# State-space decay product: one float32 product against three exact bfloat16 products

## What was changed

The rates AT are split once into three bfloat16 parts whose sum they are (the part rounded, the rest rounded, the rest of that). The masked rows are built in bfloat16 for all three parts, 128 x 3 x 4 x 128 elements by one VectorE operation, and TensorE adds three bfloat16 products in one PSUM bank. Both triangles get a bfloat16 copy. RA keeps two buffers; the scratch tiles V now lie all in RA.

```diff
-        RA = sb("RA", [P, 2, SH, P], stack=mam)
+        RA = sb("RA", [P, 3 * SH, P], stack=mam)
+        RAP = RA[:, :, :].rearrange("p a c -> p (a c)").bitcast(BF16).rearrange("p (s r h c) -> p s r h c", s=2, r=3, h=SH)
+        ATP = XN[:, 2, :].bitcast(BF16)[:, 0:NT * 3 * SH].rearrange("p (t r h) -> p t r h", t=NT, r=3)
+        tri_le_bf, tri_gt_bf = (XN[:, 3, :].bitcast(BF16)[:, i * P:(i + 1) * P] for i in range(2))
...
@@ decay(b, c), TensorE
-                    pe.matmul(ps[:, 4 + c % 2, :], tri_gt[:, :], RA[:, c % 2, :, :].rearrange("p h c -> p (h c)"),
-                              start=True, stop=True).then_inc(em_ready, 1)
+                    for r in range(3):
+                        mm = pe.matmul(ps[:, 4 + c % 2, :], tri_gt_bf[:, :], RAP[:, c % 2, r, :, :].rearrange("p h c -> p (h c)"),
+                                       start=(r == 0), stop=(r == 2))
+                    mm.then_inc(em_ready, 1)
...
@@ VectorE
+            def split_rates():
+
+                parts = [ATP[:, :, r, :] for r in range(3)]
+                rest = V[0]
+                dve.tensor_copy(tri_le_bf[:, :], tri_le[:, :]).then_inc(at_parts, 1)
+                dve.tensor_copy(tri_gt_bf[:, :], tri_gt[:, :]).then_inc(at_parts, 1)
+                dve.wait_ge(dt_step, 14)
+                dve.tensor_copy(parts[0], AT[:, :, :]).then_inc(at_parts, 1)
+                dve.wait_ge(at_parts, 3)
+                dve.tensor_tensor(rest, AT[:, :, :], parts[0], ALU.subtract).then_inc(at_parts, 1)
+                dve.wait_ge(at_parts, 4)
+                dve.tensor_copy(parts[1], rest).then_inc(at_parts, 1)
+                dve.wait_ge(at_parts, 5)
+                dve.tensor_tensor(parts[2], rest, parts[1], ALU.subtract).then_inc(at_parts, 1)
+                dve.wait_ge(at_parts, 6)
+
             def mamba():
                 time_steps()
+                split_rates()
...
                 def decay_rows(b, c):
 
                     dve.wait_ge(em_ready, b * TB + c + 1)
-                    dve.tensor_tensor(RA[:, c % 2, :, :], tri_le[:, :].unsqueeze(1).to_broadcast([P, SH, P]),
-                                      AT[:, ds(b * TB + c, 1), :].rearrange("p a h -> p (a h)").unsqueeze(2).to_broadcast([P, SH, P]),
+                    dve.tensor_tensor(RAP[:, c % 2, :, :, :].rearrange("p r h c -> p (r h) c"), tri_le_bf[:, :].unsqueeze(1).to_broadcast([P, 3 * SH, P]),
+                                      ATP[:, ds(b * TB + c, 1), :, :].rearrange("p a r h -> p (a r h)").unsqueeze(2).to_broadcast([P, 3 * SH, P]),
                                       ALU.mult).then_inc(ra_ready, 1)
```

More of the change, by code:

```diff
@@ L343, in build @@
         CZ = sb("CZ", [P, S], stack=mam)
-        RA = sb("RA", [P, 2, SH, P], stack=mam)
+        RA = sb("RA", [P, 3 * SH, P], stack=mam)
+        RAP = RA[:, :, :].rearrange("p a c -> p (a c)").bitcast(BF16).rearrange("p (s r h c) -> p s r h c", s=2, r=3, h=SH)
+        ATP = XN[:, 2, :].bitcast(BF16)[:, 0:NT * 3 * SH].rearrange("p (t r h) -> p t r h", t=NT, r=3)
+        tri_le_bf, tri_gt_bf = (XN[:, 3, :].bitcast(BF16)[:, i * P:(i + 1) * P] for i in range(2))
         MTM = sb("MTM", [P, 2, SH, P], stack=mam)
-        V = [(RA if i < 8 else MTM)[:, i // SH % 2, i % SH, :].rearrange("p (t h) -> p t h", h=SH) for i in range(9)]
+        V = [RA[:, i, :].rearrange("p (t h) -> p t h", h=SH) for i in range(9)]
         XN3 = MXB[:, :, :].rearrange("p k (t c) -> p (k t) c", c=D)
@@ L413, in build @@
         w_small = sem("w_small")
+        at_parts = sem("at_parts")
         l_ready = sem("l_ready")
```

## The program it belongs to

```python
def segsum(x):
    """(..., T) -> (..., T, T) with [i,j] = sum_{j<d<=i} x[d], 0 on diagonal, -inf above."""
    T = x.shape[-1]
    xr = jnp.broadcast_to(x[..., :, None], x.shape + (T,))
    xr = jnp.where(jnp.tril(jnp.ones((T, T), bool), -1), xr, 0.0)
    seg = jnp.cumsum(xr, axis=-2)
    return jnp.where(jnp.tril(jnp.ones((T, T), bool), 0), seg, -jnp.inf)

A_dt = -jnp.exp(A_log)[None, None, :] * dt          # dt = softplus(dt + dt_bias)
Lmat = jnp.exp(segsum(A_dt))                        # per chunk
Y_diag = jnp.einsum('bclhn,bcshn,bhcls,bcshp->bclhp', C, B, Lmat, X)
```

## Baseline

| what | value |
|---|---|
| time, median of 3 runs | 1813.46 us (1812.56 to 1817.37) |
| the profiled execution: its own time, its span | 1816.96 us, 1815.2 us |
| PE busy | 1715.2 us, 94% of the span |
| DVE busy | 1287.9 us, 71% |
| ACT busy | 940.6 us, 52% |
| POOL busy | 504.9 us, 28% |
| mean granted TensorE clock | 0.982 of full speed |

### Its profile

The page is one execution under the profiler, slowest core; times in us unless marked ns, Lnnn a source line. Parts: engine busy times, 40 slices in busy tenths (PEclk is TensorE's granted clock), DMA queues, the critical chain, the costliest instruction groups (busy, mean ns, idle before and its releaser), DMA issues.

```text
span 1815.2 us, 27571 instructions
## 1 busy us (share of the span) xinstructions
PE 1715.2 (94%) x8974; PEld 873.8 (48%) x8975; DVE 1287.9 (71%) x2537; ACT 940.6 (52%) x1848; POOL 504.9 (28%) x597
## 2 busy tenths in 40 slices
PE   5999999999999999999998999988999999989998
PEld 3233342333323333232274699544646474656995
DVE  5899878888888887889366433576686766764334
ACT  1277666677666775767732333245363736323331
POOL 4120111100121110110312566211616160734661
PEclk8699999999999999999999999998999999999999
DMA  3322211122222012220212323410000000043226
GB/s 86 59 36 36 36 36 44 18 34 36 52 43 36 17 21 36 36 36 1 94 64 108 107 93 92 138 41 23 1 30 1 29 0 23 0 167 101 92 90 200
DMA packets 70553, 99.62 MB, mean 55 GB/s; under 512 B 12977, under 2 KB 54066, under 8 KB 70194
## 3 DMA queue, kind: packets, MB, share of 16 engines
q1 hardware_dynamic: 61042, 76.05, 17.2%
q0 software_dynamic: 7680, 20.98, 3.7%
q10 hardware_dynamic: 1728, 1.27, 0.2%
HBM read 44.39 MB, written 23.07 MB: 37 GB/s over the span
## 4 chain that ended last, share of the span: by engine, by line
PE 73%; DVE 9%; POOL 7%; issue 6%; ACT 3%; DMA 1%; DVEq 0%; POOLq 0%; SPq 0%; ACTq 0%
PE ps L1125 13%; PE ps L1151 13%; PE ps L1139 11%; PE ps L1386 4%; PE ps L1105 3%; PE ps L1478 3%; PE ps L1468 3%; PE ps L1338 3%; DVE MX L1648 3%; PE ps L1292 2%; PE ps L1297 2%; PE ps L1396 2%; POOL experts_y L716 2%; POOL XR L711 2%; PE ps L1114 2%
## 5 line engine op out<-in xcount | busy, mean ns | idle before, releaser
L859 ACT ACTIVATE PB<-ps 128x512 f32<-128x512 f32 x1024 | 547.1, 599 | 248.5 <-PE ps L1139 246.6
L1648 DVE TENSOR_REDUCE MX<-ps 128x1 f32<-128x512 f32 x1024 | 639.0, 680 | 35.2 <-PE ps L1125 29.8
L1125 PE MATMUL ps<-KS,QS 96*128 96x512 bf16 x1024 | 400.4, 392 | 10.3 <-DVE MX L1648 9.7
L1139 PE MATMUL ps<-QS,KS 99*128 99x512 bf16 x1024 | 347.4, 381 | 2.5 <-ACT PB L859 2.3
L1151 PE MATMUL ps<-PB,VQ 128*32 128x512 f32 x2048 | 275.7, 605 | 0.1
L1125 PEld LDWEIGHTS ps<-KS,QS 96*128 96x128 bf16 x1024 | 99.4, 97 | 337.8 <-DVE MX L1648 279.9
L1386 PE MATMUL ps<-XRT,WT 128*128 128x128 f32 x1280 | 156.1, 275 | 3.0 <-DVE WT L1911 3.0
L1139 PEld LDWEIGHTS ps<-QS,KS 99*128 99x128 bf16 x1024 | 99.7, 98 | 118.2 <-ACT PB L859 52.4
L1386 PEld LDWEIGHTS ps<-XRT,WT 128*128 128x128 f32 x1280 | 149.4, 192 | 3.5 <-issue 1.9
L629 POOL TENSOR_TENSOR HML<-R,zeros 128x512 bf16<-128x512 f32 x30 | 38.3, 1275 | 321.3 <-DVE R L1628 321.3
L637 POOL TENSOR_TENSOR VQ<-VS,zeros 128x512 f32<-128x512 f32 x16 | 20.3, 1269 | 319.4 <-PE ps L1151 240.1
(11 more groups left out here) (249 smaller groups left out, 2453.4 us busy)
## 6 DMA issues: line engine op xcount, KB each, us to landing
QS<-HML SPq DMA_DIRECT2D x192, 64.0 KB, 3.4
KS<-HML SPq DMA_DIRECT2D x96, 128.0 KB, 4.4
ARENA<-in_w_gu SPq DMA_DIRECT2D x16, 512.0 KB, 6.9
experts_x<-XS SPq DMA_DIRECT2D x16, 512.0 KB, 2.9
XS<-experts_y SPq DMA_DIRECT2D x16, 512.0 KB, 5.1
XIN<-in_x SPq DMA_DIRECT2D x16, 256.0 KB, 4.4
X<-in_x SPq DMA_DIRECT2D x4, 1024.0 KB, 9.9
WD<-in_w_down SPq DMA_DIRECT2D x2, 2048.0 KB, 9.3
```

What stands on the lines that cost most here:

```text
L859: act.activation(PB[:, ks % 2, m, :], ps[:, (step * QH + m) % SCORE_BANKS, :], ACT.Exp, scale=float(HD) ** -0.5).then_inc(exp_done, 1)
L1125: pe.matmul(ps[:, ROW_BANK + unit % ROW_BANKS, :], QS[0:ROWS, q % STACKS, half, m, qt * P:(qt + 1) * P], KS[0:ROWS, q % STACKS, m, kh * HA ...
L1139: pe.matmul(ps[:, n % SCORE_BANKS, :], KS[0:SROWS, slot, m, kt * P:(kt + 1) * P], QS[0:SROWS, slot, half, m, :], start=True, stop=True).th ...
L1648: dve.tensor_reduce(MX[:, n:n + 1], ps[:, ROW_BANK + unit % ROW_BANKS, :], AX.X, ALU.max).then_inc(max_taken, 1)
```

## On the chip

New time over old: 1.0113, so slower.

The changed kernel takes 1836.28 us (median, 1833.96 to 1840.20) against 1813.91 us of the kernel before: ratio 1.0113, 95% interval 1.0099 to 1.0126, so it is 18 to 23 us slower.

What follows compares the result with a forecast made beforehand. VectorE was taken to bound each batch's decay stage; 12.6 us for batches 1 to 3, 1 us for batch 0 and 1 us for the clock were summed as 14.5 us, giving 1828 us, range 1820 to 1836.

Steps and rivals of the forecast that it cites:

- three terms, 12.6, 1 and 1 us: Longer builds in batches 1 to 3, 12.6 us; batch 0, 1 us; a lower TensorE clock in three batches, 1 us.
- The main cause: Decay stage: VectorE writes 1536 elements per row build, 1.76 us, which is 1.07 us more per build.
- That VectorE and not the product bounds the stage: Decay stage of each batch: VectorE's builds and norm tiles, 7.4 of 8.8 us in batch 1, set its length.
- The rate of the build: VectorE's row build: stays at 1.04 ns an element, since the rate operand is repeated along the innermost dimension.
- the way to the other side: Row build at two elements a cycle, near 0.96 us, kernel at 1813 us; chance of within 0.3% 0.10.
- the term of 4.2 us per batch: Decay stages, batches 1 to 3: six builds' 6.4 us less 1.4 us waits and 0.8 us tail; 12.6 us together.
- The waits: VectorE's short waits for TensorE in the decay stage: 1.4 us per batch that longer builds would fill.
- The early builds: Two of eight builds per batch, batches 1 to 3: free, within the 3.08 us VectorE idles before the stage.
- The tail: TensorE's tail in batches 1 to 3: 0.8 us per batch taken off the builds' added 6.4 us.
- The clock: Decay stages, batches 1 to 3: TensorE fed only every 2.2 us, clock may fall from 1.00; 1 us, a guess.
- Batch 0: Splitting, about 1.6 us, and slower builds eat into time VectorE waited for ScalarE and a slow TensorE; 1 us.

## Looking back

### Why the prediction was right in direction and short in size

The forecast was 1828 us, 14.5 us above the kernel before, because VectorE bounds the decay stage and its row build would grow from 0.69 to 1.76 us. Measured were 1836.3 us, at the upper end of the forecast's range of 1820 to 1836 us, and, in a second session, 1835.0 us; that is 22 and 18 us above the kernel before. (The forecast's three terms, 12.6, 1 and 1 us, add to 14.6 us.)

**The main cause was called and is shown.** The changed build writes 1536 elements in place of 512 at the same 1.04 ns an element, 1.750 us each. Writing 1024 more elements per chunk in the kernel before, with its float32 product kept, gave 1837.35 us; building a third of the rows in the changed kernel, with its three products kept, gave 1812.89 us against 1815.88 us before. What was changed in the product costs nothing; it saved 2 to 6 us where the build stayed short, and the long build outweighs that.

**That VectorE and not the product bounds the stage** was called for both kernels and holds for the changed one alone. A norm tile is the layer norm of one chunk of the batch before, on VectorE between two builds. From the first norm tile of batch 1 to the end of the last, the kernel before kept TensorE busy for 8.24 of 8.83 us and VectorE for 6.83 us. The chain that ended last ran through both: 2.51 us for two chunks, 1.07 us of them a build and a norm tile, 1.31 us two transposes and the product, the rest handovers. So the product was on the path, and shorter products with a build of the old length did shorten this stretch, from 8.83 to 8.19 us. With the long build VectorE set the pace alone, busy for 12.77 of 12.90 us.

**The rate of the build** was forecast to stay at 1.04 ns an element, because the rates are repeated along the innermost dimension, with the double rate and 1813 us as the way to the other side. With an operand that steps by one in its place the same 1536 elements took 0.957 us (0.96 was forecast) and the kernel 1813.85 us. So it is the element count at the rate which that repetition brings, not the count by itself, that made the change a loss.

**What failed is the term of 4.2 us per batch**. It was made of 6.4 us for six builds, less 1.4 us of VectorE's waits for TensorE and 0.8 us of TensorE's tail (its work behind VectorE's last tile), with two more builds counted as free in the 3.08 us that VectorE idled before the stage. With TensorE's clock kept at full, by making each product but the last of a batch twice, each batch lost 4.83 us (of which up to 0.2 us can be the repeated products' own), in three parts:

- Between the first norm tile and the end of the last the stage grew by 4.08 us (8.83 to 12.91). The waits were undersized: the forecast took them as the stage less the sum of the operations' durations, but neighbouring operations on VectorE overlap by some 0.08 us in the trace, so VectorE was idle for 2.00 us there and not 1.4 us. Its busy time in the stage grew by 5.9 to 6.0 us, and all but 0.1 us of the idle time was used up.
- The early builds were not free, and the first norm tile came 0.96 us later in its batch. The builds fit in the idle time by their length, but the layer-norm moments sit between them, and GpSimd's two operations after the moments, which make the scale of the norm tiles, are held while a build runs. The build ahead of the moments grew by 1.07 us and GpSimd's first operation by 1.06 us (0.56 to 1.62), while the chain had 1.3 us to spare before, 0.1 us of it for the handover.
- The tail and the work behind it gave back only 0.2 us, and not 0.8 us (4.08 + 0.96 - 0.21 = 4.83).

That's 14.5 us for three batches against the forecast 12.6 us.

**The clock** was put at 1 us, as a guess. TensorE waited about 0.9 us in most chunks, and the mean granted clock of these stages was 0.85 to 0.89 where it had been 1.00: a part of each stage ran at half of full speed (1.2 in place of 2.4 GHz), and so did a part of the work behind in two batches of three. With each product but the last made twice, so that TensorE waited only 0.2 to 0.4 us in a chunk, the clock stayed at 1.00 throughout, and the three batches were 2.3 and 2.8 us shorter than in the two traces of the changed kernel. Most of that lies behind the stage. The kernel times alone (1833.15 against 1834.95 us) do not separate the two, so the size rests on these traces. That the waits bring on the low clock behind the stage is likely but not shown, as it also fell to 0.97 there behind single stages that had run at 1.00.

**Batch 0** was put at 1 us and cost -0.3 and +0.5 us in the two traces. With the short build, splitting included, this batch was 2.9 us faster than before (78.29 against 81.21), and the long build takes back just that. The shorter products are not alone in the 2.9 us, since the granted clock of the decay stage was 0.86 there against 0.78 before.

By the traces this sums to 16.4 and 17.7 us (batches 1 to 3 by 16.8 and 17.3, batch 0 by -0.3 and +0.5), which fits the second session's 18 us. It also fits the first session's two profiled executions, 1835.08 against 1816.96 us, 18.1 us apart. The 4 us more between that session's medians are in neither of its traces, since the profiled execution was 3.1 us above the median for the kernel before and 1.2 us below it for the changed one; the intervals of the two sessions overlap at 18 to 21 us.

### What to carry to other kernels

Before an engine's work is cut into bfloat16 parts, count what the engine that prepares them has to write: here 0.2 us was to be won per product on TensorE, and 1.06 us was added per build on VectorE, which had only 2.0 us of idle time for six builds. This multiply of two bfloat16 operands on VectorE was no faster than in float32 until both stepped by one in the innermost dimension; a value that is repeated there might be laid out so that the repetition falls on an outer dimension, or come in as a per-partition scalar (neither was tried with the rates). Take an engine's idle time from its busy time in the stretch, not from a sum of durations, which counts overlaps twice. And idle time of an engine is free only for work that nothing else waits for: look at what stands behind the new work in its queue, and at what GpSimd has to do beside it.

### What the runs showed of the hardware

- VectorE's multiply of two SBUF operands: 128x512 in float32 693 ns and in bfloat16 691 ns, 128x1536 in bfloat16 1750 ns with an operand repeated along the innermost dimension and 957 ns with both stepping by one.
- A short GpSimd operation on SBUF data that starts during such a build ends within 0.1 us of the build's end: 128x8 elements took 0.20 us with no build beside them, 0.56 us beside a 0.66 us build, 0.82 us beside one of 0.92 us and 1.62 us beside one of 1.72 us. A longer one, 1.64 us by itself, took 3.04 us, and 1.50 us of them came after the build beside it had ended. The Trainium skill, "SBUF — State Buffer", section "Who interferes with whom", says that a VectorE instruction with two SBUF inputs contends with a GpSimd instruction that reads SBUF, and that the port pair they share is an exclusive lock; the traces agree, the double-rate build included.
- In stages where TensorE idled some 0.9 us in a chunk of 2 us, a part of the work ran at 1.2 GHz (mean granted clock 0.85 to 0.89, two traces). With 0.65 us of each gap filled by repeated products it stayed at 2.4 GHz (one trace), and the kernel with more matmuls was no slower (1833.15 against 1834.95 us).
